# Weighted rows and scan results of a graph kernel's first phase moved to PSUM

**Profiler page.** The page is one execution under the profiler, slowest core; times in us unless marked ns, Lnnn a source line. Parts: engine busy times, 40 slices in busy tenths (PEclk is TensorE's granted clock), DMA queues, the critical chain, the costliest instruction groups (busy, mean ns, idle before and its releaser), DMA issues.

```text
span 9162.4 us, 305438 instructions
## 1 busy us (share of the span) xinstructions
PE 6871.3 (75%) x103650; PEld 5753.5 (63%) x103650; DVE 6386.8 (70%) x24530; ACT 3117.5 (34%) x7253; POOL 6645.8 (73%) x6813
## 2 busy tenths in 40 slices
PE   3444444444388888888888888988888889888897
PEld 2333333343277777777757777777776777777775
DVE  7777777777766676667766667676776666676766
ACT  2343343434233333333333333333333333333333
POOL 5777777777467777777757777777765777777773
PEclk8666666666657666666776666566667675666656
DMA  4222222222111111111111111111111111111111
GB/s 66 39 40 39 39 39 39 40 39 39 37 41 37 36 37 36 36 37 36 37 37 36 36 36 37 36 36 37 36 33 39 37 36 36 37 36 37 36 36 46
DMA packets 423383, 349.00 MB, mean 38 GB/s; under 512 B 243053, under 2 KB 301325, under 8 KB 423055
## 3 DMA queue, kind: packets, MB, share of 16 engines
q0 software_dynamic: 212992, 220.23, 13.6%
q1 hardware_dynamic: 210319, 127.86, 5.4%
HBM read 307.59 MB, written 40.00 MB: 38 GB/s over the span
## 4 chain that ended last, share of the span: by engine, by line
PE 33%; POOL 32%; issue 17%; DVE 10%; ACT 3%; DVEq 2%; DMA 2%; ACTq 0%; POOLq 0%; SPq 0%
POOL rows_raw L456 32%; PE ps L915 11%; PE ps L874 8%; PE ps L911 7%; PE ps L890 4%; ACT hot_t L676 3%; DVE ps L1314 2%; DVEq L1352 2%; DVE shared L1267 1%; DMA rows_raw<-x_ext,idx 1%; DVE agg_raw L1278 1%; DVE shared L1266 1%; PE ps L826 1%; PE ps L812 1%; PE ps L799 1%
## 5 line engine op out<-in xcount | busy, mean ns | idle before, releaser
L456 POOL DMA_INDIRECT rows_raw<-q_table,idx x4992 | 4740.9, 950 | 1549.4 <-issue 1503.8
L1278 DVE TENSOR_TENSOR agg_raw<-agg_raw,ps 128x128 f32 x4992 | 1410.4, 283 | 1471.7 <-PE ps L874 938.1
L915 PE MATMUL ps<-shared,hot_t 128*128 128x64 bf16 x29952 | 2293.5, 228 | 0.0
L456 POOL DMA_INDIRECT rows_raw<-x_ext,idx x1664 | 1818.7, 1093 | 583.7 <-issue 583.7
L911 PE MATMUL ps<-w_e,edge_f 51*128 51x64 bf16 x14976 | 1569.8, 223 | 800.4 <-ACT hot_t L676 793.3
L874 PE MATMUL ps<-shared 128*128 128x64 bf16 x29952 | 1882.1, 230 | 19.2 <-DVE agg_raw L1278 18.1
L915 PEld LDWEIGHTS ps<-shared,hot_t 128*128 128x128 bf16 x29952 | 1562.1, 118 | 387.9
L874 PEld LDWEIGHTS ps<-shared 128*128 128x128 bf16 x29952 | 1704.5, 125 | 21.9 <-DVE agg_raw L1278 21.6
L676 ACT COPY hot_t<-ps 128x512 bf16<-128x512 bf16 x2496 | 1397.5, 590 | 837.7 <-PE ps L890 835.3
L911 PEld LDWEIGHTS ps<-w_e,edge_f 51*128 51x128 bf16 x14976 | 846.2, 108 | 1237.5 <-ACT hot_t L676 876.8
L1267 DVE TENSOR_SCALAR shared<-iota,relc 128x256 bf16<-128x256 bf16 x5016 | 1493.4, 298 | 0.0
(11 more groups left out here) (164 smaller groups left out, 5284.1 us busy)
## 6 DMA issues: line engine op xcount, KB each, us to landing
rows_raw<-q_table,idx POOLq DMA_INDIRECT x4992
edge_f<-e_parts SPq DMA_DIRECT2D x312, 192.0 KB
rows_raw<-x_ext,idx POOLq DMA_INDIRECT x1664
e_parts<-x_t_raw SPq DMA_DIRECT2D x104, 192.0 KB, 2.1
x_t_raw<-in_edge_t SPq DMA_DIRECT2D x104, 128.0 KB
q_table<-shared SPq DMA_DIRECT2D x75, 128.0 KB, 2.0
idx<-in_src_cols SPq DMA_DIRECT2D x416, 8.0 KB
x_ext<-xs_t SPq DMA_DIRECT2D x2, 1617.0 KB, 21.7
```

What stands on the lines that cost most here:

```text
L456: nc.gpsimd.indirect_dma_start(dest[:, b, t, :], None, table, IndirectOffsetOnAxis(ap=idx[:, b, t:t + 1], axis=0)).then_inc(s, 16)
L915: last = nc.tensor.matmul(o, hot_t[:, p % 2, tt, j * PART:(j + 1) * PART], win[:, H * (q % 2) + t, j * PW + s * D:j * PW + (s + 1) * D], s ...
L1278: v.tensor_tensor(a, a, agg_slot(tau)[:, :, 0:D], ALU.add).then_inc(s_acc, 1)
```

**Timings so far.**

- time, median of 3: 9157.59 us (9152.11 to 9160.63)
- profiled execution: 9164.23 us, span 9162.4 us
- GpSimd busy: 6645.8 us (73%)
- VectorE busy: 6386.8 us (70%)
- TensorE busy: 6871.3 us (75%)
- ScalarE busy: 3117.5 us (34%)
- gathers of the first phase (L456, from x_ext): 1664, busy 1818.7 us, mean 1093 ns; idle before them 583.7 us
- gathers of the second phase (L456, from q_table): 4992, busy 4740.9 us, mean 950 ns; idle before them 1549.4 us
- VectorE idle before L1044, from 200 to 1000 us: 177.4 us in 35 waits, for gathered rows
- L1278 (VectorE, one operand in PSUM, 128 columns): mean 283 ns
- L1314 (VectorE, one operand and result in PSUM, 512 columns): mean 702 ns

**Reference program.**

```python
el = z @ attn_l
er = z @ attn_r
e = jax.nn.leaky_relu(el[src] + er[dst], negative_slope=0.2)
m = jax.ops.segment_max(e, dst, num_segments=n)
ex = jnp.exp(e - m[dst])
den = jax.ops.segment_sum(ex, dst, num_segments=n)
a = ex / den[dst]
rst = jax.ops.segment_sum(z[src] * a[:, None], dst, num_segments=n)
x = _layernorm(x + elu(rst))
```

**Patch.** The product `weighted` (16 x 64 columns instead of 16 x 65) and the second forward scan's result move from SBUF to PSUM. The scans and the subtraction L1097 read the turned scores in PSUM directly, without the copy L1061. The ones column's product is the weight itself, so its three parts are made from `w_col`, which gets two buffers, by small operations of their own. The scores' sums by destination (`er`) move to the banks 6 and 7 to make room.

```diff
@@ -214,13 +212,14 @@
             return ps[:, 4 + tile % 4 // 2, 256 * (tile % 2):256 * (tile % 2) + 256].rearrange(
                 "p (j d) -> p j d", j=2)
 
-        def er_bank(b):
-            return ps[:, 2 + b, 0:3 * K].rearrange("p (t s) -> p t s", s=3)
+        weighted = ps[:, 2:4, :].rearrange("p c (t d) -> p (c t) d", d=D)
 
         def misc(b):
             m = ps[:, 6 + b, :]
             return {"e_t": m[0:K, 0:PART], "ends": m[0:1, 128:128 + 2 * K], "carry": m[0:K, 160:162],
-                    "w_t": m[:, 192:192 + K], "resc": m[:, 224:225]}
+                    "w_t": m[:, 192:192 + K], "resc": m[:, 224:225],
+                    "er": m[:, 256:256 + 3 * K].rearrange("p (t s) -> p t s", s=3),
+                    "fwd": m[0:K, 320:320 + PART]}
 
 
         s_in = sem("s_in")
@@ -302,7 +301,7 @@
         block = ctx.enter_context(nc.Block())
 
         N_XIN, N_IN = 3, 5
-        CH0 = 42
+        CH0 = 40
         N_NM = 6
         PH = GI * GU
 
@@ -543,11 +542,13 @@
             def hi0(i2, c):
 
                 act.wait_ge(s_wf, i2 + (c + 1))
-                nc.scalar.copy(wparts[:, c % 2, 0, :, :], weighted[:, :, :]).then_inc(s_whi, 1)
+                nc.scalar.copy(wparts[:, c % 2, 0, :, 0], w_col[:, c % 2, :])
+                nc.scalar.copy(wparts[:, c % 2, 0, :, 1:D + 1], weighted).then_inc(s_whi, 1)
 
             def mid0(i2, c):
                 act.wait_ge(s_wrest, i2 + (c + 1))
-                nc.scalar.copy(wparts[:, c % 2, 1, :, :], weighted[:, :, :]).then_inc(s_wmid, 1)
+                nc.scalar.copy(wparts[:, c % 2, 1, :, 0], w_col[:, c % 2, :])
+                nc.scalar.copy(wparts[:, c % 2, 1, :, 1:D + 1], weighted).then_inc(s_wmid, 1)
 
             def iter0(i, first):
                 i16, i2 = held(act, i * 16), held(act, i * 2)
@@ -712,7 +713,7 @@
                     for tt in range(2):
                         for j in range(2):
                             last = nc.tensor.matmul(
-                                er_bank(c % 2)[:, 2 * k + tt, :], hot_t[:, p % 2, tt, j * PART:(j + 1) * PART],
+                                misc(c % 2)["er"][:, 2 * k + tt, :], hot_t[:, p % 2, tt, j * PART:(j + 1) * PART],
                                 er_win[:, c % 2, 2 * k + tt, 3 * j:3 * j + 3], start=(j == 0), stop=(j == 1))
                     last.then_inc(s_er, 1)
 
@@ -1007,12 +1008,14 @@
 
             def part_rest(i2, c):
                 dve.wait_ge(s_whi, i2 + (c + 1))
-                v.tensor_tensor(weighted[:, :, :], weighted[:, :, :], wparts[:, c % 2, 0, :, :], ALU.subtract
+                v.tensor_tensor(w_col[:, c % 2, :], w_col[:, c % 2, :], wparts[:, c % 2, 0, :, 0], ALU.subtract)
+                v.tensor_tensor(weighted, weighted, wparts[:, c % 2, 0, :, 1:D + 1], ALU.subtract
                                 ).then_inc(s_wrest, 1)
 
             def part_lo(i2, c):
                 dve.wait_ge(s_wmid, i2 + (c + 1))
-                v.tensor_tensor(wparts[:, c % 2, 2, :, :], weighted[:, :, :], wparts[:, c % 2, 1, :, :], ALU.subtract
+                v.tensor_tensor(wparts[:, c % 2, 2, :, 0], w_col[:, c % 2, :], wparts[:, c % 2, 1, :, 0], ALU.subtract)
+                v.tensor_tensor(wparts[:, c % 2, 2, :, 1:D + 1], weighted, wparts[:, c % 2, 1, :, 1:D + 1], ALU.subtract
                                 ).then_inc(s_wlo, 1)
 
             def edge_lo(i2, c):
@@ -1041,7 +1044,7 @@
 
                     dve.wait_ge(s_rows0[b], i * (16 * K) + 16 * K)
                     dve.wait_ge(s_er, i16 + (8 * b + 8))
-                    ch.link(v.tensor_reduce(ere[:, :], er_bank(b), AX.X, ALU.add))
+                    ch.link(v.tensor_reduce(ere[:, :], misc(b)["er"], AX.X, ALU.add))
                     ch.link(v.tensor_tensor(ere[:, :], ere[:, :], rows0[:, b, :, D + 1], ALU.add))
                     v.scalar_tensor_tensor(ec[:, :], ere[:, :], SLOPE, ere[:, :], ALU.mult, ALU.max
                                            ).then_inc(s_ec, 1)
@@ -1058,8 +1061,8 @@
 
 
                     dve.wait_ge(s_et, i2 + (b + 1))
-                    ch.link(v.tensor_copy(e_row[:, :], misc(b)["e_t"]))
-                    v.tensor_tensor_scan(fwd[:, :], same[:, 0:PART], e_row[:, :], -BIG, ALU.min, ALU.max)
+                    e_row = misc(b)["e_t"]
+                    v.tensor_tensor_scan(fwd[:, :], same[:, 0:PART], e_row, -BIG, ALU.min, ALU.max)
                     v.tensor_tensor_scan(bwd[:, ::-1], same[:, 1:PART + 1][:, ::-1], e_row[:, ::-1], -BIG,
                                          ALU.min, ALU.max).then_inc(s_ends, 1)
 
@@ -1088,13 +1091,14 @@
 
                     dve.wait_ge(s_carryt, i2 + (b + 1))
                     ch.link(v.tensor_copy(carry_col[:, :], misc(b)["carry"]))
-                    ch.mark(v.tensor_tensor_scan(fwd[:, :], same[:, 0:PART], e_row[:, :], carry_col[:, 0:1],
+                    fwd_full = misc(b)["fwd"]
+                    ch.mark(v.tensor_tensor_scan(fwd_full, same[:, 0:PART], e_row, carry_col[:, 0:1],
                                                  ALU.min, ALU.max))
                     ch.link(v.tensor_tensor_scan(bwd[:, ::-1], same[:, 1:PART + 1][:, ::-1], e_row[:, ::-1],
                                                  carry_col[:, 1:2], ALU.min, ALU.max))
                     ch.mark(v.tensor_scalar(resc[:, 1:2], same[0:1, 0:1], 0.0, 1.0 / BIG, ALU.max, ALU.mult))
-                    ch.link(v.tensor_tensor(bwd[:, :], fwd[:, :], bwd[:, :], ALU.max))
-                    v.tensor_tensor(shift[:, :], e_row[:, :], bwd[:, :], ALU.subtract).then_inc(s_shift, 1)
+                    ch.link(v.tensor_tensor(bwd[:, :], fwd_full, bwd[:, :], ALU.max))
+                    v.tensor_tensor(shift[:, :], e_row, bwd[:, :], ALU.subtract).then_inc(s_shift, 1)
 
                     ch.mark(v.tensor_tensor(resc[:, 0:1], fwd_chain[:, b, 0:1], bwd[0:1, 0:1], ALU.subtract))
                     ch.join()
@@ -1103,11 +1107,11 @@
                     fill(3)
 
                     dve.wait_ge(s_wt, i2 + (b + 1))
-                    ch.mark(v.tensor_copy(w_col[:, :], misc(b)["w_t"]))
+                    ch.mark(v.tensor_copy(w_col[:, b, :], misc(b)["w_t"]))
                     ch.link(v.scalar_tensor_tensor(resc_col[:, :], misc(b)["resc"], first_hot[:, b:b + 1],
                                                    resc_col[:, :], ALU.mult, ALU.add))
-                    v.tensor_tensor(weighted[:, :, :], rows0[:, b, :, 0:D + 1],
-                                    w_col[:, :].unsqueeze(2).to_broadcast([PART, K, D + 1]), ALU.mult
+                    v.tensor_tensor(weighted, rows0[:, b, :, 1:D + 1],
+                                    w_col[:, b, :].unsqueeze(2).to_broadcast([PART, K, D]), ALU.mult
                                     ).then_inc(s_wf, 1)
 
                     blk = load_blocks(dve, regs, block_row, (i * 2 + b) * K, 1)[0]
```

More of the change, by code:

```diff
@@ L113, in build @@
         shared = sb("shared", [PART, max(n_hot + n_win + n_msg, NB * D)])
-        weighted = sb("weighted", [PART, K, D + 1])
         rel = sb("rel", [PART, TILES + K], BF16)
@@ L148, in build @@
         ec = sb("ec", [PART, K])
-        e_row = sb("e_row", [K, PART])
         dst_row = sb("dst_row", [K, 2, PART + 2], I32)
@@ L159, in build @@
         w_row = sb("w_row", [K, PART])
-        w_col = sb("w_col", [PART, K])
+        w_col = sb("w_col", [PART, 2, K])
         resc = sb("resc", [1, 2])
```

**Effect.** The edit saved 1.6% of the run time.

| | before | after |
|---|---|---|
| time, median | 9159.11 us (9152.11 to 9162.51) | 9016.76 us (9003.85 to 9025.94) |
| ratio, 95% interval | | 0.9841 (0.9825 to 0.9856) |
| span of the profiled execution | 9162.4 us | 9013.3 us |
| first gather to last gather, first phase | 2349.8 us | 2190.1 us |
| gathers of the first phase, busy | 1818.7 us | 1657.9 us |

The kernel became 142 us (1.6%) faster, well clear of the noise. Medians and ranges here are of executions in the usual state; one of the ten of a kernel further down, the one with the scans alone changed, took 9650.65 us in the other state and is left out.

What follows compares the result with a forecast made beforehand. GpSimd's gathers were taken to pace the first phase, at 22.7 us a chunk against 20.0 undelayed: 104 chunks give 275 us at most, about 235 expected, with 15% of the delay left. Forecast 8925 us, range 8870 to 9020.

Steps and rivals of the forecast that it cites:

- The main cause: First phase: VectorE and GpSimd share an SBUF access that a PSUM operand releases; 2.7 us a chunk are at stake.
- The sum: First phase: 104 x (22.7 - 20.0) = 275 us at most, about 235 us of gain expected.
- the three long VectorE operations: First phase, L1109, L1010 and L1015: all operands in SBUF before; the change gives all three a PSUM operand.
- 2.00 us of idle time before a gather: First phase: GpSimd idle for 2.00 us until L1010 ended, counted among the delays beside the long VectorE operations.
- the small subtractions (0.4 us each) and the small scans: First phase, L1067, L1021 and the scans: they stay, so perhaps 15% of the delay remains.
- 1024 columns with a PSUM operand: VectorE's long operations: should take about 1.26 us, against 1.24 for 1040 columns now, so nothing lost.
- VectorE would come near its limit: First phase after the change: VectorE's bound over two buffers is 19.4 us a chunk; jitter can cost some.

**Why the prediction was right, and where it missed.**

**The main cause stands.** In the first phase GpSimd issues indirect gathers back to back and sets the pace. VectorE's long operations with both inputs in SBUF held back a gather to their end: the subtraction that makes the low part of the weighted rows held 102 gathers by 163.6 us, the other subtraction on them 88 by 38.6 us. With the weighted rows in PSUM both hold none, and the gathers' busy time fell from 1818.7 to 1657.9 us, the kernel by 142 us. With the rows alone moved to PSUM it took 8999.5 us, with the scans alone changed 9149.5 us, where the kernel before took 9178.4 us. Two extra multiplications a chunk cost 39 us more with both inputs in SBUF than with one in PSUM, and nothing at all in the latter case. The scans' half of the change brought nothing on top: the first phase is 11 us shorter with the rows alone than with both.

The Trainium skill, page "SBUF — State Buffer", section "Who interferes with whom", says that VectorE's second input from SBUF comes through a read interface shared with GpSimd, and that a VectorE operation with at most one SBUF input, outside its two-port modes, doesn't contend with GpSimd. The product and the subtractions agree: 99 to 101 holds at the product with two SBUF inputs, 0 with one. The first two scans don't seem to: with one input in SBUF, one in PSUM and the result in SBUF, they ran while the wait of 74 gathers began. The same section infers that the descriptors of a DMA issued by GpSimd are not held by a VectorE `tensor_tensor` with two SBUF inputs, since they need the write side. Here the measurement differs, and decides: 102 gathers ended 0.82 us after the low-part subtraction.

**The gain was forecast too large, and the range held narrowly.** The forecast was 8925 us; the measured 9016.8 us lies 3 us inside the slow end of the range, 9020, one of its four executions (9025.9 us) outside it, and the changed kernel run again, on a chip where the kernel before took 9197.3 us, took 9035.1 us. That the range held is in part luck. By a 2% mark the outcome, 1.6%, counts as the same time, to which the prediction gave 0.04.

The sum said 22.7 us a chunk now, 20.0 without any delay, about 15% of the difference left, 235 us gained. The period after was 21.1 us (800 us x 16 / 607 gathers), so 1.1 of the 2.7 us stayed, about 40%: 85.2 us of holds and some 25 us of gaps. Three steps made the difference:

- *That the three long VectorE operations (the product and the two subtractions) get a PSUM operand, and so are all freed.* True of the words, wrong in effect for the product: it got a PSUM result, but the rows and the weights that it reads are both in SBUF. It held 28 gathers by 25.6 us before and 99 by 27.6 us after. With the weights read in PSUM it held none.
- *That 2.00 us of idle time before a gather, "until the moment L1010 ended", was a wait for that subtraction.* It was a coincidence. The kernel after has the same gap while that subtraction reads PSUM:

```profile
942.63 1.23 DVE L1012 TENSOR_TENSOR ps<-ps,shared 128x1024 f32<-128x1024 f32 x1
...
943.75 0.94 POOL L455 DMA_INDIRECT rows_raw<-x_ext,idx  x1 [2.00 <-issue]
```

  Such gaps of 2 to 3 us come 14 times in the first phase of each kernel that was run, one every 7 chunks (112 gathers), 24 us beyond the usual 0.3 us in the kernel before and 26 us in the kernel after. None of the changes to VectorE's operations removed them; what they are is open.
- *That the small subtractions (0.4 us each) and the small scans, which stay, would leave perhaps 15% of the delay.* These were undersized. The small subtraction for the edge features (0.39 us) and the scans just before it stood in the shadow of the long subtraction right behind them, to whose end the gather waited anyway. With the long one no longer holding, 89 gathers waited for the end of the small one, or in half of the cases for that of the new 16-column subtraction behind it: 49.6 us, the largest hold left. 13 us of it passed before the small subtraction began, while the first scans ran, though these now read the scores in PSUM. What in the scans holds a gather was not tried.

In the balance of the profiled executions the first phase lost 159.7 us and the rest of the kernel took 10.6 us more, nearly all of it from the first to the last gather of the second phase (6464.0 us before, 6474.5 after). Nothing of the change acts there, and over all profiled executions that stretch went from 6452.6 to 6508.7 us. So those 10 us lie within what it varies by from run to run.

**Two other steps.** That 1024 columns with a PSUM operand cost about 1.26 us held (1.21 to 1.23 us). That VectorE would come near its limit did not show: from 200 to 1000 us it still waited 141.8 us for rows, and with two more multiplications (2.4 us a chunk, one input in PSUM) the phase was no longer.

**What to carry to other kernels.**

Where GpSimd issues many gathers and paces the kernel, look for VectorE operations with both inputs in SBUF, and count the gathers that end a fixed time (here 0.82 us) after them. For the elementwise operations here, moving one input to PSUM freed the gathers, the result's place didn't matter, and a 1024-column operation still took 1.21 to 1.23 us. Expect part of the gain to go to the next such operation, which the long one had hidden. And before an idle gap is put down to the operation that ends with it, look whether the gap comes back at a fixed period.

**What the runs showed of the hardware.**

- Of two extra multiplications of 1.22 us back to back, both inputs in SBUF, a waiting gather went ahead of the second (101 of 101). In the kernel before it went ahead of none: where the 0.39 us subtraction was followed at once by the long one, 102 gathers were held to the long one's end. What decides between the two is open.
- The one-hot comparisons (128 x 256 bf16, one large SBUF input and one value a partition, 0.31 us) held gathers too, but little: 109 of 1664 by 8.0 us before and 53 by 4.9 us after.
- The second forward scan, over only 16 partitions, held a gather in 102 chunks (9.3 us) with both inputs and its result in SBUF, and none with one input and the result in PSUM. In the kernel after, the wait of 74 gathers began while the first two scans ran, with one input in PSUM and the result in SBUF. Whether a scan's result has to leave SBUF too was not tried.
